# Norm factors as exp(-0.5 ln(var + eps)) on ScalarE and VectorE instead of powers on GpSimd, in a selective-scan and feed-forward block

**Profiler page.** How to read it: one execution, slowest core, us unless ns; L and a number is a source line. 1 busy time by engine, 2 the same in 40 slices (tenths; PEclk the granted TensorE clock), 3 DMA queues, 4 the chain that set the end, 5 groups by cost and what they waited for, 6 DMA issues and landing times.

```text
span 2762.5 us, 33964 instructions
## 1 busy us (share of the span) xinstructions
PE 2162.3 (78%) x11684; PEld 1773.5 (64%) x11684; DVE 2115.6 (77%) x3672; ACT 1619.8 (59%) x2650; POOL 2272.6 (82%) x1832
## 2 busy tenths in 40 slices
PE   3475888888888888888888888888888888888766
PEld 1364666766766676676766667666666767666755
DVE  3478879788786978878696887869788886978940
ACT  3263755756575575657557565755756575575533
POOL 1499989989798998979899897989989898998930
PEclk7686988888798888879888898989889898988877
DMA  2303031130303103030310303031130303103000
GB/s 67 127 1 134 1 112 31 30 113 1 120 24 108 35 22 121 1 119 24 108 35 16 127 1 120 23 111 32 28 115 1 120 24 109 34 21 114 1 16 8
DMA packets 73645, 162.61 MB, mean 59 GB/s; under 512 B 11616, under 2 KB 37728, under 8 KB 73216
## 3 DMA queue, kind: packets, MB, share of 16 engines
q1 hardware_dynamic: 73472, 160.44, 17.5%
HBM read 150.91 MB, written 9.50 MB: 58 GB/s over the span
## 4 chain that ended last, share of the span: by engine, by line
POOL 38%; DVE 21%; PE 18%; issue 11%; ACT 11%; DMA 1%; SPq 0%; DVEq 0%; POOLq 0%; ACTq 0%
POOL ring L1265 16%; POOL ring L1258 12%; DVE ring L981 6%; PE psum_f L565 5%; DVE psum_da L981 5%; PE psum_f L555 4%; DVE ring L989 2%; PE psum_y L523 2%; PE psum_f L436 2%; ACT wide L847 2%; ACT L847 1%; ACT psum_da L711 1%; ACT wide L838 1%; PE psum_f L494 1%; POOL rms L1329 1%
## 5 line engine op out<-in xcount | busy, mean ns | idle before, releaser
L1258 POOL TENSOR_TENSOR ring<-ws_sb,bcb 128x1024 f32<-128x1024 f32 x448 | 1067.5, 2389 | 29.7 <-DVE ws_sb L1037 16.5
L1265 POOL TENSOR_TENSOR ring<-ring,bcb 128x1024 f32<-128x1024 f32 x368 | 868.3, 2360 | 155.6 <-DVE state L993 154.8
L711 ACT ACTIVATE psum_da<-dt,a_sb 128x512 f32<-128x512 f32 x896 | 592.8, 685 | 363.4 <-DVE ring L989 229.2
L981 DVE TENSOR_TENSOR_SCAN ring<-psum_da,state,ring 128x512 f32<-128x512 f32 x532 | 652.2, 1268 | 50.6 <-ACT psum_da L711 48.7
L523 PE MATMUL psum_y<-ident,ring 128*128 128x128 f32 x4096 | 590.4, 299 | 86.7 <-POOL ring L1265 85.9
L523 PEld LDWEIGHTS psum_y<-ident,ring 128*128 128x128 f32 x4096 | 537.7, 157 | 178.2 <-POOL ring L1265 109.8
L555 PE MATMUL psum_f<-h_t,w_sb 128*128 128x256 f32 x1024 | 315.2, 464 | 112.5 <-DVE qs_sb L1050 61.4
L981 DVE TENSOR_TENSOR_SCAN psum_da<-psum_da,state,ring 128x512 f32<-128x512 f32 x252 | 323.2, 1283 | 80.8 <-ACT psum_da L711 66.3
L555 PEld LDWEIGHTS psum_f<-h_t,w_sb 128*128 128x128 f32 x1024 | 231.0, 235 | 178.7 <-DVE qs_sb L1050 67.0
L565 PE MATMUL psum_f<-w_sb,wide 128*128 128x257 f32 x1024 | 254.5, 405 | 38.6 <-ACT wide L847 38.6
L565 PEld LDWEIGHTS psum_f<-w_sb,wide 128*128 128x128 f32 x1024 | 203.5, 204 | 73.3 <-ACT wide L847 42.8
(11 more groups left out here) (183 smaller groups left out, 3321.7 us busy)
## 6 DMA issues: line engine op xcount, KB each, us to landing
bcb<-rows SPq DMA_DIRECT2D x224, 512.0 KB, 5.4
stage<-x SPq DMA_DIRECT2D x16, 512.0 KB, 4.9
bcb<-rows SPq DMA_DIRECT2D x32, 256.0 KB, 3.4
x<-x SPq DMA_DIRECT2D x16, 512.0 KB, 4.2
out<-x SPq DMA_DIRECT2D x16, 512.0 KB, 3.2
ncb_bc<-rows SPq DMA_DIRECT2D x16, 256.0 KB, 4.2
w_sb<-w SPq DMA_DIRECT2D x2, 1024.0 KB, 8.4
rows<-soft SPq DMA_DIRECT2D x16, 68.0 KB
```

What stands on the lines that cost most here:

```text
L711: e.activation(dst, dt_of(c, m), ACT.Exp, scale=a_sb[:, m, 2 * i + a:2 * i + a + 1]).then_inc(s_da, 1)
L981: e.tensor_tensor_scan(dst, in0, in1, 0.0 if first(c) else state[:, m, n:n + 1], ALU.mult, ALU.add).then_inc(s_scan, 1)
L1258: e.tensor_tensor(ring[:, p % RING, :, :], wb, bcb[:, 2 * i:2 * i + 2, 0, :], ALU.mult).then_inc(s_u, 1)
L1265: e.tensor_tensor(ring[:, p % RING, :, :], ring[:, p % RING, :, :], bcb[:, 2 * i:2 * i + 2, 1, :], ALU.mult).then_inc(s_p_pool, 1)
```

**Old kernel.**

- profiled execution, its own time: 2764.25 us
- its span: 2762.5 us
- GpSimd (POOL) busy: 2272.6 us (82%)
- TensorE (PE) busy: 2162.3 us (78%)
- VectorE (DVE) busy: 2115.6 us (77%)
- ScalarE (ACT) busy: 1619.8 us (59%)
- GpSimd ring products, L1258 and L1265: 1067.5 us + 868.3 us
- chain that ended last, by engine: POOL 38%; DVE 21%; PE 18%; issue 11%; ACT 11%

**Task.**

```python
def _layernorm(x, axis=-1, eps=1e-05):
    m = jnp.mean(x, axis=axis, keepdims=True)
    v = jnp.var(x, axis=axis, keepdims=True)
    return (x - m) / jnp.sqrt(v + eps)

# attention part: a selective scan over 4096 positions, 512 channels x 16 states
def _rmsnorm(v, w):
    return v * jax.lax.rsqrt(jnp.mean(v * v, axis=-1, keepdims=True) + RMS_EPS) * w
...
Bn = _rmsnorm(B_raw + B_bias, B_norm_w)
Cn = _rmsnorm(C_raw + C_bias, C_norm_w)
dt = softplus(dt_in * W_dt[:, 0] + b_dt); lam = sigmoid(lam_in)
Br, Cr = _rope(Bn, cos_a, sin_a), _rope(Cn, cos_a, sin_a)
dA = jnp.exp(A[None, None] * dt[..., None])
u = (1.0 - lam_e) * dt_e * dA * Bx_prev + lam_e * dt_e * Bx
# per position: h = dA_ * h + u_;  y = sum(h * C_)
y = (y + x_path * D) * silu(z);  return y @ W_out.T

# feed-forward part
h = layer_norm(x, ln1_g, ln1_b) @ ternary_quant(w1).T + b1
h = layer_norm(gelu(h), ln2_g, ln2_b)
return h @ ternary_quant(w2).T + b2

# the whole, x of [2, 4096, 256]
x = x + _layernorm(attn(_layernorm(x)))
x = x + _layernorm(ffn(_layernorm(x)))
```

**Patch.** The four `factors` of layer norms leave GpSimd: ScalarE makes Ln and Exp, and VectorE makes -mean x factor in one step. Of the hidden norm's factors and of the RMS norm's, GpSimd keeps the sums and ScalarE takes the power; the RMS norm's second half becomes a step of its own (`scale_bc`). Many steps in the tables get other numbers.

```diff
 ACT_AT = {
-    "norm_x": -23, "move_x": -21, "silu_x": -18, "lam": -16, "om_diag": -10, ...
+    "fac_x": -23, "fac_bc": -12, "fac_attn": 42, "fac_ffn": 45, "fac_hid0": 57, "fac_hid1": 67, "fac_last": 68,
+    "norm_x": -22, "move_x": -21, "silu_x": -19, "lam": -16, "om_diag": -11, ...
 }
 DVE_AT = {
-    "x_stats": -23, ... "w0": -3, "q0": -3, "w1": 0, "q1": 2, "w2": 9, "q2": 10, "w3": 21, "q3": 22, ...
-    "attn_sum": 45, ...
+    "nmr_x": -23, "nmr_attn": 43, "nmr_ffn": 45, "nmr_last": 68, "x_stats": -23, ...
+    "w0": -4, "q0": -4, "w1": -2, "q1": 0, "w2": 9, "q2": 10, "w3": 22, "q3": 24, ... "attn_sum": 44, ...
 }
 POOL_AT = {
-    "x": -23, "om": -15, "bc": -15, "angles": -12, "rope": -11, "attn": 43, "ffn": 45, "hid0": 57, "hid1": 67,
-    "last": 68,
+    "om": -15, "bc": -13, "scale_bc": -12, "angles": -13, "rope": -12, "hid0": 56, "hid1": 67,
 }
 SP_AT = {
-    "x": -25, "rows": -6, "pieces": -5, "blast": 23, "res": 43, "out": 70,
+    "x": -27, "rows": -16, "pieces": -3, "blast": 28, "res": 43, "out": 74,
 }
...
# ScalarE
+            def factors(of, c, scale, eps):
+                _, mv2, rstd2, nmr2 = small[of]
+                w.wait_ge(s_var[of], c + 1)
+                step(e.activation(nmr2[:, 0, :], mv2[:, :, 1], ACT.Ln, scale=scale, bias=eps_sb[:, eps:eps + 1]))
+                after_step()
+                e.activation(rstd2[:, :], nmr2[:, 0, :], ACT.Exp, scale=-0.5).then_inc(s_rstd[of], 1)
+
+            def hidden_factors(c, half):
+                ...
+                step(e.activation(nmr2[:, 0, sl], nmr2[:, 0, sl], ACT.Ln, bias=eps_sb[:, 0:1]))
+                after_step()
+                e.activation(rstd2[:, sl], nmr2[:, 0, sl], ACT.Exp, scale=-0.5).then_inc(s_rstd["hidden"], 1)
+
+            def rms_factors(c):
+                w.wait_ge(s_ms, c + 1)
+                step(e.activation(ms[:, :, :], ms[:, :, :], ACT.Ln, scale=1.0 / NS, bias=eps_sb[:, 2:3]))
+                after_step()
+                e.activation(rms[:, :, :], ms[:, :, :], ACT.Exp, scale=-0.5).then_inc(s_rms, 1)
...
# VectorE
+            def mean_factors(of, c):
+                _, mv2, rstd2, nmr2 = small[of]
+                w.wait_ge(s_rstd[of], c + 1)
+                w.wait_ge(s_normed[of], c)
+                e.scalar_tensor_tensor(out=nmr2[:, 1, :], in0=mv2[:, :, 0], scalar=-1.0, in1=rstd2[:, :],
+                                       op0=ALU.mult, op1=ALU.mult).then_inc(s_nmr[of], 1)
...
# GpSimd
-            def factors(of, c, scale, eps):
-                ...
-                step(e.tensor_scalar(nmr2[:, 0, :], mv2[:, :, 1], scale, eps, ALU.mult, ALU.add))
-                after_step()
-                step(e.tensor_tensor(rstd2[:, :], nmr2[:, 0, :], minus_half[:, 0:NJ], ALU.pow))
-                after_step()
-                step(e.tensor_tensor(nmr2[:, 1, :], mv2[:, :, 0], rstd2[:, :], ALU.mult))
-                after_step()
-                e.tensor_scalar(nmr2[:, 1, :], nmr2[:, 1, :], -1.0, None, ALU.mult).then_inc(s_rstd[of], 1)
...
             # hidden norm
-                step(e.tensor_scalar(nmr2[:, 0, sl], nmr2[:, 0, sl], 0.0, LN_EPS, ALU.max, ALU.add))
-                after_step()
-                e.tensor_tensor(rstd2[:, sl], nmr2[:, 0, sl], minus_half[:, 0:2], ALU.pow).then_inc(s_rstd["hidden"], 1)
+                e.tensor_scalar(nmr2[:, 0, sl], nmr2[:, 0, sl], 0.0, None, ALU.max).then_inc(s_hid_var, 1)
...
             # RMS norm
-                step(e.tensor_scalar(ms[:, :, :], ms[:, :, :], 1.0 / NS, RMS_EPS, ALU.mult, ALU.add))
-                after_step()
-                half8 = minus_half[:, 0:2 * NJ].rearrange("p (j a) -> p j a", a=2)
-                step(e.tensor_tensor(rms[:, :, :], ms[:, :, :], half8, ALU.pow))
-                after_step()
+                e.tensor_tensor(ms[:, :, :], bc_sq[:, :, 0, :], bc_sq[:, :, 1, :], ALU.add).then_inc(s_ms, 1)
+
+            def scale_bc(c):
+                w.wait_ge(s_rms, c + 1)
```

More of the change, by code:

```diff
@@ L26 @@
 FILLS = (
[4 rows of a table removed]
-    ("prep_bias", -15, 2), ("prep_mean", -15, 3), ("dtp", -18, 0), ("ssm", -18, 3), ("mean", -13, 2), ("cum", -13, 0),
[3 rows of a table removed]
[4 rows of a table added]
+    ("prep_mean", -9, 3), ("dtp", -18, 0), ("ssm", -18, 3), ("mean", -13, 2), ("cum", -13, 3), ("rowt", -10, 1),
+    ("ht0", 48, 2), ("ht1", 48, 3), ("up00", 50, 2), ("up01", 52, 3), ("up02", 49, 1), ("up03", 52, 2),
+    ("dn0a", 54, 2), ("dn0b", 54, 3), ("up10", 58, 3), ("up11", 57, 1), ("up12", 60, 2), ("up13", 61, 0),
+    ("dn1a", 63, 2), ("dn1b", 63, 3),
 )
 SCRATCH = (
-    ("e0", -3, 1), ("e1", 0, 1), ("e2", 9, 1), ("e3", 20, 1), ("sec0", -16, 1), ("sec1", -16, 1), ("sec2", -15, 3),
-    ("sec3", -14, 0),
+    ("e0", -3, 3), ("e1", 0, 1), ("e2", 8, 1), ("e3", 19, 1), ("sec0", -16, 1), ("sec1", -16, 1), ("sec2", -16, 3),
+    ("sec3", -17, 0),
 )
 PE_AT = {
-    "dn0": (54, 54, 55), "dn1": (63, 63, 66), "sq0": 57, "sq1": 66,
+    "dn0": (54, 54, 54), "dn1": (63, 64, 64), "sq0": 54, "sq1": 66,
 }
 ACT_AT = {
-    "norm_x": -23, "move_x": -21, "silu_x": -18, "lam": -16, "om_diag": -10, "soft0": -17, "soft1": -16, "soft2": -15,
[4 rows of a table removed]
+    "fac_x": -23, "fac_bc": -12, "fac_attn": 42, "fac_ffn": 45, "fac_hid0": 57, "fac_hid1": 67, "fac_last": 68,
+    "norm_x": -22, "move_x": -21, "silu_x": -19, "lam": -16, "om_diag": -11, "soft0": -17, "soft1": -16, "soft2": -14,
[4 rows of a table added]
 }
 DVE_AT = {
[3 rows of a table removed]
+    "nmr_x": -23, "nmr_attn": 43, "nmr_ffn": 45, "nmr_last": 68, "x_stats": -23, "ssm": -16, "dt0": -16, "dt1": -15,
+    "dt2": -14, "dt3": -13, "sums": -12, "cum": -12, "w0": -4, "q0": -4, "w1": -2, "q1": 0, "w2": 9, "q2": 10,
+    "w3": 22, "q3": 24, "blast": 23, "attn_stats": 42, "attn_sum": 44, "hid0": 57, "hid_out0": 58, "hid1": 67,
+    "hid_out1": 68, "last_stats": 68, "last_sum": 70,
 }
 POOL_AT = {
-    "x": -23, "om": -15, "bc": -15, "angles": -12, "rope": -11, "attn": 43, "ffn": 45, "hid0": 57, "hid1": 67,
-    "last": 68,
+    "om": -15, "bc": -13, "scale_bc": -12, "angles": -13, "rope": -12, "hid0": 56, "hid1": 67,
 }
 SP_AT = {
-    "x": -25, "rows": -6, "pieces": -5, "blast": 23, "res": 43, "out": 70,
+    "x": -27, "rows": -16, "pieces": -3, "blast": 28, "res": 43, "out": 74,
 }
@@ L169, in block_kernel @@
         om = sb("om", [P, NJ])
-        minus_half = sb("minus_half", [P, 16])
+        minus_one = sb("minus_one", [P, NJ])
+        eps_sb = sb("eps_sb", [P, 3])
         part_sb = sb("part_sb", [P, NJ, 2, NF])
@@ L223, in block_kernel @@
         s_normed = {n: semaphore("s_normed_" + n) for n in ("x", "attn", "ffn", "last")}
-        s_hid_out = semaphore("s_hid_out")
+        s_nmr = {n: semaphore("s_nmr_" + n) for n in ("x", "attn", "ffn", "last")}
+        s_hid_var, s_ms, s_rms = semaphore("s_hid_var"), semaphore("s_ms"), semaphore("s_rms")
         s_soft, s_om, s_om_diag, s_cum = semaphore("s_soft"), semaphore("s_om"), semaphore("s_om_diag"), semaphore("s_cum")
@@ L690, in normalise @@
                 _, _, rstd2, nmr2 = small[of]
-                w.wait_ge(s_rstd[of], n)
+                w.wait_ge(s_nmr[of], n)
                 for j in range(NJ):
@@ L695, in normalise @@
                 ins.then_inc(s_normed[of], 1)
+            def factors(of, c, scale, eps):
[5 more added lines that the diff above has]
+            def hidden_factors(c, half):
+                _, _, rstd2, nmr2 = small["hidden"]
+                sl = slice(2 * half, 2 * half + 2)
+                w.wait_ge(s_hid_var, 2 * c + half + 1)
+                if c:
+                    wait_read(w, f"dn{half}a", c - 1)
+                    wait_read(w, f"dn{half}b", c - 1)
+                step(e.activation(nmr2[:, 0, sl], nmr2[:, 0, sl], ACT.Ln, bias=eps_sb[:, 0:1]))
[6 more added lines that the diff above has]
+                e.activation(rms[:, :, :], ms[:, :, :], ACT.Exp, scale=-0.5).then_inc(s_rms, 1)
             def norm_x(c):
@@ L767, in ffn_norm @@
                 _, _, rstd2, nmr2 = small["ffn"]
-                w.wait_ge(s_rstd["ffn"], c + 1)
+                w.wait_ge(s_nmr["ffn"], c + 1)
                 wait_full(w, "xt1", min(c + 2, NCH - 1))
@@ L861, in scalar_program @@
             e.preload_act_table_set(SCAN_TABLE)
+            w.wait_ge(s_setup, 1)
             w.wait_ge(s_const, CONST)
@@ L885, in scalar_program @@
                         move_gated(c, m)
+                for c in due(s, ACT_AT["fac_x"]):
+                    factors("x", c, 1.0, 0)
+                for c in due(s, ACT_AT["fac_attn"]):
+                    factors("attn", c, 1.0, 0)
+                for c in due(s, ACT_AT["fac_ffn"]):
+                    factors("ffn", c, 1.0 + LN_EPS, 1)
+                for c in due(s, ACT_AT["fac_last"]):
+                    factors("last", c, 1.0, 0)
+                for half in range(2):
+                    for c in due(s, ACT_AT[f"fac_hid{half}"]):
+                        hidden_factors(c, half)
+                for c in due(s, ACT_AT["fac_bc"]):
```

(54 more changed lines are left out.)

**Outcome.** Run time went up by 1.2%.

The changed kernel takes 2797.47 us (median of 4 runs, 2796.24 to 2804.98), the kernel before 2765.02 us. The ratio is 1.0121, with a 95% interval of 1.0101 to 1.0141: slower by 1.2%. The profiled execution took 2798.66 us, its span is 2796.9 us.

What follows compares the result with a forecast made beforehand. GpSimd was taken to bound the kernel where the change acts, though not alone. Between 66 us back by chain share and 130 us less 32 us of waiting, it took 80 us: 2764.7 - 80 = 2685 us, range 2630 to 2745.

Steps and rivals of the forecast that it cites:

- What the removal is worth: Layer-norm factors, RMS power and hidden-norm powers leave GpSimd: 10.9 us a chunk, 174 us over 16 chunks.
- GpSimd's share of the chain of waits: GpSimd is 38% of the whole span's chain; removed time counted only at that share returns 66 us.
- the chain of one chunk: Factors of last, x and attn and the RMS power lie on it: about 8 of 160 us, 130 us in all.
- New waiting at 32 us: VectorE, already at 81%, becomes the next bound and gives back about 2 us a chunk, 32 us.
- The moved steps at no price: Steps with new numbers in the tables: could not be priced, only widened the range.
- VectorE's new steps: Four tiny steps a chunk, under 1 us, with perhaps 0.7 us waiting at each for ScalarE's round trip.
- The strongest way to the other side: ScalarE stands before a late Ln, delaying the scan's exponentials: 12 us a chunk of stalls, about 2780 us; slower 0.08.

Runs made afterwards that it cites:

- matrix work put back: Removal with every moved step (no division by norms), but steps of scan weights, gated blocks, z, output product and feed-forward part as before: 2781.9 us.

**Why the prediction was wrong.**

Predicted were 2685 us (2630 to 2745) and a chance of 0.88 for faster; measured were 2797.5 us, slower by 1.2%.

**The main cause.** The change took GpSimd work away that was worth 73 us, and the two things that it put in its place, the new factors in the queues of ScalarE and VectorE and the moved steps, cost 106 us together. With GpSimd's work removed and nothing put in its place the kernel took 2691.7 us, 73 us less than before. Four kernels without the norms' powers on GpSimd tell what the two parts of the change cost on top of that:

| | steps of before | steps of the change |
|---|---|---|
| no new factors | 2691.7 us | 2772.6 us |
| factors on ScalarE and VectorE | 2799.3 us | 2797.5 us (the changed kernel) |

The new factors alone cost 108 us, the moved steps alone 81 us, and both together 106 us, not 189. Either alone is enough to undo the gain, and the two do not add up, so the loss of 33 us against the kernel before cannot be dealt out between them in one way. Counted factors first it is -73, +108, -2; counted steps first it is -73, +81 and +25. These 25 are +33 for the mean part on VectorE (moved to ScalarE, the changed kernel took 2764.6 us) and -8 for the rest of the new factors. Only one cost is shown down to its mechanism: a place in ScalarE's queue, 53 of the 108 us. In the upper row GpSimd keeps one small step for each norm, and with the moved steps ScalarE stands 43.5 us in 2000 for that of the attn norm (1.0 us without), so a part of the 81 us may belong to that pairing.

**What the removal is worth: about right.** The prediction counted 174 us taken from GpSimd and weighed them twice: 66 us by GpSimd's share of the chain of waits, and 130 us by the chain of one chunk, less 32 us of new waiting. It took 80 us as the net. The removal alone freed GpSimd of 143 us of busy time (the change 160) and gave 73 us, 79 by the ratio. So the share of the chain was the better guide and the one chunk's chain had the gain at nearly twice its size; that the net of 80 us comes so near the measured gain before all costs is luck.

**New waiting at 32 us: the step that failed.** The prediction set only VectorE's round trips to ScalarE, 2 us a chunk, against the gain. The kernel that its sum describes, with the new factors and every step of before, took 2799.3 us and not 2685: 108 us above the removal alone. The larger half was a wait on ScalarE that the sum had at nothing. ScalarE takes its program in order, and where its trace was read the hidden norm's Ln stood 3.7 us behind a copy whose input from TensorE was late, and VectorE stood 2.6 us for the factor. With that Ln ahead of the copy the kernel took 2746.7 us, 53 us less. Even so it stays 55 us above the removal alone, and above the upper end of the forecast range, 2745 us. Those 55 us are not split by any run; moving the mean part to ScalarE as well gave 2744.0 us, no difference by the ratios.

**The moved steps at no price: the second step that failed.** The prediction said that it could not price them and let them only widen the range. Without new factors they cost 81 us; with the powers still on GpSimd 75 us (2840.3 us); with the new factors 2 us less than nothing (2797.5 against 2799.3 us). One turn of a block put back by two steps on TensorE alone made the changed kernel 48 us slower (2845.2 us). So in this kernel, where each engine takes its work in order and is busy 59 to 82% of the time, what stands before what is worth as much as the work itself. The mechanism of the 81 us is open. VectorE's new waits for TensorE (85 us in 2000) and for GpSimd (65 us) looked like it, but with the steps of the matrix work put back both were gone from the middle of the run and the kernel still took 2781.9 us: 3.9 us a chunk came back in some places and 4.4 were lost in another. What of the 81 us was theirs is not shown. That the moved steps cost nothing beside the new factors may be because they free the hidden norm's Ln: VectorE's wait for its factor is 4.3 us in all with them and 39.4 us with the steps of before. That is a reading, and no run tests it.

**VectorE's new steps: the size nearly right in one place, the mechanism half.** The prediction gave 32 us of waiting for the round trip to ScalarE; in the changed kernel the mean part cost 33 us. But the round trips are only 20 us of VectorE's idle time (0.6 us each, two of the four norms). What was missed is that a step with both inputs in SBUF stands while GpSimd's product runs: 0.16 us alone, 1.22 us on average for the x norm, 5.92 us at most. An old addition is caught by the same, in the kernel before too: 1.8 us on average there, 3.0 in the changed kernel, 1.4 with the moved steps and the old factors. So that the two numbers agree is luck, and with the steps of before the mean part cost nothing that can be measured.

**The strongest way to the other side: half of it is there.** The prediction let ScalarE stand before a Ln whose input is late, and the exponentials of the scan come late with it. The first half happens: in the middle 2000 us of the changed kernel ScalarE stands 224 us before the Lns of the hidden, attn, last and x norms (106, 53, 33 and 32 us). The second half does not: the scans wait 54 us for ScalarE's exponentials there, and waited 155 us in the kernel before.

**What to carry to other kernels.**

Price a diff's reordering apart from its arithmetic, and then both together. A kernel that only leaves the work out tells what the gain is worth, and the same kernel with the new order tells what the order costs there. Do not add the two costs up: here 108 and 81 us made 106. When a short dependent step goes to another in-order engine, look at what stands ahead of it in that queue and when that is released, not at how busy the engine is: here the place was worth 53 us and the arithmetic half a microsecond a time. A long wait that appears with a change is a suspect and not a price: take it away in a run before you blame it. And a tiny VectorE step with both inputs in SBUF is not tiny beside a GpSimd stream; look at its mean over several places in the schedule before taking the shortest one.

**What the runs showed of the hardware.**

VectorE and GpSimd hold each other up in both directions. In the changed kernel L1130 (both inputs in SBUF, 1.23 us at least) began at 1274.28 us beside a GpSimd product that ended at 1276.43, and ended at 1277.51; the next GpSimd product, from 1276.39, took 3.34 us in place of 2.37:

```profile
1274.07 2.36 POOL L1313 TENSOR_TENSOR ring<-ws_sb,bcb 128x1024 f32<-128x1024 f32 x1
...
1274.28 3.23 DVE L1130 TENSOR_TENSOR x<-x,stage 128x1024 f32<-128x1024 f32 x1
...
1276.39 3.34 POOL L1320 TENSOR_TENSOR ring<-ring,bcb 128x1024 f32<-128x1024 f32 x1
```

VectorE's product with one input in PSUM, L1039, took 0.68 us each of its 288 times, beside the same products too. The Trainium skill, "SBUF — State Buffer", section "SBUF: two separate sides", calls the shared pair of ports an exclusive lock that the instruction which starts first holds to its end. The trace agrees for this pair of steps. It goes further in one point: two steps of the x norm (5.92 and 5.23 us) stood through the rest of one product and two whole ones that started after them, so the waiting engine does not always come next.

TensorE's clock was low behind a long wait, though not only there. The windows of the changed kernel (length, busy times, granted clock as the third number from the end) cover a stretch before the hidden norm's sums of one half, these sums (1205.2 to 1211.3 us), and the sums of the other half, which TensorE runs behind a wait of 5.74 us for the gate (1248.9 to 1254.6 us):

```profile
1199.00:1206.00 7.00, 5.85 (x31) 4.83 (x29) 6.91 (x11) 2.96 (x5) 7.00 (x4) 0.98 0.00 0
1206.00:1211.00 5.00, 5.00 (x27) 5.00 (x27) 1.17 (x4) 1.27 (x3) 1.91 (x1) 0.51 0.01 3
1254.00:1262.00 8.00, 7.39 (x35) 7.22 (x35) 4.47 (x7) 5.25 (x11) 5.78 (x3) 0.50 0.00 0
```

The granted clock was 1.00 from 1246 to 1252 us, while TensorE worked and then stood, and 0.50, the lower of the two levels (1.2 GHz), behind the wait. There the 32 small products of the sums took 6.96 us, and VectorE stood 3.56 us for them. But it was also 0.51 from 1206 us on, where TensorE had stood only 1.15 us just before. Over the span the mean of such a product is 326 ns in the changed kernel and 290 ns before; for the kernels without the powers it is 294 ns with the steps of before, 325 ns with the moved steps and 282 ns with the matrix work put back. So it goes with the moved steps of the matrix work and not with the factors. The kernel with 282 ns was no faster (2781.9 us), so shorter products alone did not pay. The mean clock of the whole execution fell from 0.866 to 0.847 with the moved steps and stayed at 0.847 with the matrix work put back. How much of the 81 us this is was not tried.
